# The first matmul of a transformer block as three reduced-precision products: GNN and mixer kernel, one core

## The chip, the cores and the metric

The kernel runs on one core of a Trainium2 chip. The metric is the device time of one execution in microseconds (us). A core has a matmul engine (PE in the profile, its weight loads PEld), a vector engine (DVE), a scalar engine (ACT), a general engine (POOL, which here issues the gathers), and a queue engine for plain DMA (SP). They run their own instruction lists and meet at semaphores only.

## The reference

All sizes: 3125 nodes of 256 features, 100000 edges, four mixer layers with a hidden width of 1024, eight heads.

```python
# graph branch: one message per edge, summed by destination
tmp = jax.nn.relu(jnp.concatenate([h[edge_src], w], axis=1) @ W1.T + b1)
h_N = jax.ops.segment_sum(tmp, edge_dst, num_segments=h.shape[0])
# mixer branch, four layers
for i in range(DEPTH):
    h = _layernorm(x, ln1_g[i], ln1_b[i])
    x = x + _linear_attn(h, Wq[i], Wk[i], Wv[i], Wo[i], bo[i])
    h = _layernorm(x, ln2_g[i], ln2_b[i])
    x = x + (jax.nn.gelu(h @ W1[i] + b1[i], approximate=False) @ W2[i] + b2[i])
# both are added to x; a top-2 mixture of 16 experts follows
```

## The kernel before

The nodes lie in 25 tiles of 125 (T), taken in five groups of five tiles (GT = 5, NG = 5). The mixer has four layers; a layer passes twice over its five groups: a first pass for keys and values, a short middle part (context, queries of group 0), and a second pass, the function `second`, which is where the change lies. So `second` runs 20 times.

The graph branch is woven into the mixer. Its edges are cut into 224 edge steps; one edge step is 500 edges of one block of nodes. In a step POOL has issued four gathers of 125 rows (`G<-P_d`, L426), PE multiplies the edge attributes into two banks (L365), DVE adds the gathered rows in two halves (`z`, L405), ACT takes the relu (`zr`, L373), DVE makes the low part (`zl`, L379) and the one-hot matrix of the next step (`onehot`, L392), and in the next step PE sums by destination with eight float32r products (L357, L358), whose result DVE adds to `agg` (L385). `G` holds two steps. POOL's gathers of a step wait until DVE has read the same half of `G` two steps earlier:

```python
v = nc.gpsimd.snap(ge * (2 * PG) + (j // 2 + 1))
nc.gpsimd.wait_ge(z_done, v)
```

PE, ACT, DVE and POOL each meet the edge steps at fixed places of their own lists; nothing reorders them. A run of `second` holds eight of them, step(0) to step(7), in this order:

- DVE: residual rows and statistics, five normalised tiles `hn` (L1521), step(0), step(1), `normalised(g + 1)`, step(2) to step(4), query rows of the next group (L1465, L1467), step(5), output rows with step(6), the softmax of the queries and step(7) among them.
- ACT: five tiles of `TT` from a bank, scaled and shifted (`features`, L810; a tile is two instructions), step(0), then sixteen gelus (L901: eight values of f, for each a piece of 375 and one of 250 columns), with step(1) to step(4) after f = 0, 2, 4, 6, then the `TT` tiles of the next group (again L810), step(5) and the exponential of the queries (L879).
- PE: transposes of the queries and `M_s` rows, step(0), transposes of `hn` (L1021), then the W1 products (L1156): for each f and piece two float32 matmuls (k = 0, 1), which the trace shows as four instructions; step(1) to step(4) after f = 0, 2, 4, 6; transposes of the next group, its query rows (L1027 with `Wq_s`), step(5), and the W2 rows (L1027 with `hid`) with step(6) and step(7).

Results of the transposes and of W1 go through three banks in turn (`RING`), which ACT empties. `TT` has one spare column after the third tile (`PAD` = 375). The layer's weights are loaded by DMA long before they are used (`wF_in` for W1 and W2).

Of the kernel before, what the change touches and what calls it, by code (L numbers as in the profile page):

```python
# [11 lines left out]
def build(nc, x, src, dst, edge_attr, gnn_W1, gnn_b1, gnn_W2,  # L12
# [8 lines left out]
    T = 125  # L21
    NT = N // T
    GT = 5
# [43 lines left out]
    with ExitStack() as ctx:  # L67
# [26 lines left out]
        Wq_s, Wk_s, Wv_s, Wo_s = (sb(f"W{n}_s", [128, KD, D]) for n in "qkvo")  # L94


        W1_s = sb("W1_s", [128, KD, FF])
        W2_s = sb("W2_s", [128, NF, D])
        lnp = sb("lnp", [128, L * 8])
# [6 lines left out]
        Wst = sb("Wst", [128, 4 * D], bf16)  # L106

        hn = sb("hn", [T, GT, D])
        es = sb("es", [T, GT, D])
        qe = sb("qe", [T, GT, D])  # L110

        inv_tile = over("inv_tile", [T, NT, 2 * MT], bf16)
        PAD = PC[0][1] * T
        TTW = GT * T + 1
        TT = sb("TT", [128, KD, TTW])
        xT_all = over("xT", [128, 2, KD, 128], f32)
        xT_room = sb("xT_room", [128, 2 * KD * 128])
        QT = sb("QT", [128, KD, GT * T])
        V5 = sb("V5", [T, GT, KD, 129])
        eT = sb("eT", [128, KD, GT * T])  # L120
        hid = sb("hid", [128, NF, GT * T])
        M_s = sb("M_s", [128, KD, D])
# [173 lines left out]
        hn_done = sem("hn_done")  # L296
        wA_in, wQ_in, wF_in = sem("wA_in"), sem("wQ_in"), sem("wF_in")

        a_stat, a_aggr, a_mv, a_std, a_rstd = (sem(n) for n in ("a_stat", "a_aggr", "a_mv", "a_std", "a_rstd"))
        b_stat, b_aggr, b_std, b_rstd = (sem(n) for n in ("b_stat", "b_aggr", "b_std", "b_rstd"))  # L300
        l_init, k_max, m_new, nb_done, cd_done, m_cp, corr_done = (sem(n) for n in (
# [488 lines left out]
        def _(act):  # L790
# [51 lines left out]
            with act.Fori(0, L) as l:  # L842
# [37 lines left out]
                uM, rM = l * RING_L + (RING_A + RING_M), l * ROW_L + (ROW_A + ROW_M)  # L880
                edges(l * EG_L + (EG_FIRST + EG_M), 0)
                copy_tile(uM, 0, ctxT[:, :, :], 128)
                q_softmax(rM, l * NG)
                edges(l * EG_L + (EG_FIRST + EG_M), 1)

# [98 lines left out]
        def _(pe):  # L984
# [75 lines left out]
            with pe.Fori(0, L) as l:  # L1060
# [65 lines left out]


                pe.wait_ge(wF_in, l * 32 + 32)
                pe.sem_inc(settle_pe, 1)

                def second(g, last=False):
                    n0, h0 = l * NG + g, l * HN_L + g * (2 * GT) + (2 * NT + GT)
                    u0 = l * RING_L + g * RING_GB + (RING_A + RING_B)
                    r0 = l * ROW_L + g * ROW_GB + (ROW_A + ROW_B)
                    rF = GT if last else 2 * GT
                    step = lambda i: edges(l * EG_L + g * 4 + (EG_FIRST + EG_B + i // PG), i % PG)
                    bias_row = lambda w: (onesb[:, 0:T], brow[:, ds(l * (2 * D) + w * D, D)])
                    pe.wait_ge(q_norm, n0 + 1)
                    for j in range(GT):
                        tile_T(u0 + j, j, qe[:, j, :])  # L1140
                    for j in range(GT):
                        pe.wait_ge(ring_act, u0 + j + 2)
                        row(r0 + j, j, [(QT[:, k, j * T:(j + 1) * T], M_s[:, k, :]) for k in range(KD)] + [bias_row(0)])
                    step(0)
                    for j in range(GT):
                        pe.wait_ge(hn_done, h0 + j + 1)
                        tile_T(u0 + GT + j, GT + j, hn[:, j, :])
                    for f in range(NF):
                        part = slice(128 * f, 128 * f + 128)
                        for pc, (a, b) in enumerate(PC):  # L1150
                            loc = 2 * GT + 2 * f + pc
                            if f == 0:
                                pe.wait_ge(ring_act, u0 + (GT + b + 1))
                            to = slot(u0 + loc, loc)
                            for k in range(KD):
                                ins = pe.matmul(to[:, 0:(b - a) * T], W1_s[:, k, part], TT[:, k, TT_PIECES[pc]],  # L1156
                                                start=k == 0, stop=k == KD - 1)
                            ins.then_inc(ring_full, 1)
                        if f % 2 == 0:
                            step(f // 2 + 1)  # L1160
                    if not last:
                        normalised(h0 + GT, u0 + 2 * GT + 2 * NF, 2 * GT + 2 * NF)
                        queries(u0 + 2 * GT + 2 * NF, r0 + GT, GT)
                    step(5)
                    pe.wait_ge(ring_act, u0 + (2 * GT + 2 * NF + 1))
                    for j in range(GT):
                        if j % 2:
                            step(6 + j // 2)
                        row(r0 + rF + j, rF + j, [(hid[:, f, j * T:(j + 1) * T], W2_s[:, f, :]) for f in range(NF)] + [bias_row(1)])
# [102 lines left out]
        def _(dve):  # L1272
# [127 lines left out]
                dve.wait_ge(a_out[i], len(range(i, AC, AB)) * 48)  # L1400
            dve.wait_ge(xn_out, 16)


            with dve.Fori(0, L) as l:
                dve.wait_ge(a_std, l + 1)
# [75 lines left out]
                                  ALU.mult).then_inc(cn_done, 1)  # L1481
                edges(eM, eM, 0)
                queries(rM, 0, l * NG)
                q_softmax(l * NG)
                dve.wait_ge(rk_done, l + 1)
                for h in range(KD):
# [4 lines left out]
                def second(g, last=False):  # L1491
# [28 lines left out]
                    for j in range(GT):  # L1520
                        dve.tensor_scalar(hn[:, j, :], tile(X, g * GT + j), mv5b[:, j, 0:1], rs5b[:, j:j + 1],  # L1521
                                          ALU.subtract, ALU.mult).then_inc(hn_done, 1)
                    step(0)
                    step(1)
                    if not last:
# [214 lines left out]
```

## Time and profile before

| | us |
|---|---|
| three runs | 2685.7, 2691.92 (median), 2696.36 |
| the profiled execution, its whole time | 2685.7 |
| its span, first to last instruction | 2682.9 |
| mean granted clock of PE | 0.904 of full |

The profile comes from one execution. "Busy" of an engine is the time in which an instruction of it ran; for a matmul it includes the time until its result has landed, so that matmuls that follow each other overlap in the record and their cost in a stream is the distance between starts. In a row with idle time, the releaser is the instruction or DMA whose end came last before the engine went on.

### The profile page before, as it was taken

The numbers are of one execution on the slowest core, as the hardware profiler recorded it, in microseconds if no ns is written. First come the engines' busy times: TensorE is split into PE (matmuls) and PEld (weight loads), VectorE is DVE, ScalarE is ACT, GpSimd is POOL, SyncE is SP. The second block draws the span as 40 slices with busy tenths as digits, with TensorE's granted clock in tenths as the row PEclk, the third lists the DMA queues.
The fourth block names the chain that finished last, engine by engine and source line by source line (L and its number), as shares of the span: only waits on it lengthen the run. The fifth ranks groups of instructions, "written<-read, shape, count | busy, mean of one in ns | idle before, by whom it ended". The sixth has DMA issues, their size and how long they took to land. (4 is left out here: it accounts for less than half of the span.)

```text
span 2682.9 us, 44007 instructions
## 1 busy us (share of the span) xinstructions
PE 2088.6 (78%) x10686; PEld 1673.1 (62%) x10686; DVE 1592.4 (59%) x3709; ACT 1062.4 (40%) x2363; POOL 1338.3 (50%) x1224
## 2 busy tenths in 40 slices
PE   1438788997879888978888897888889775599930
PEld 1326667776667666766666776666667565499930
DVE  3747766675776666667666666776667545411126
ACT  1225434443544444444444443544444233133310
POOL 3144556666456555655555566465556600232245
PEclk9769999998999999989899999989999887699975
DMA  6532222223222222232222224222222312499943
GB/s 163 165 90 52 64 61 66 65 66 96 61 65 71 59 61 58 70 97 58 70 63 61 61 68 106 53 62 59 58 59 67 95 53 72 162 335 331 330 149 94
DMA packets 261104, 261.16 MB, mean 97 GB/s; under 512 B 148507, under 2 KB 193426, under 8 KB 260942
## 3 DMA queue, kind: packets, MB, share of 16 engines
q0 software_dynamic: 124672, 132.82, 20.1%
q1 hardware_dynamic: 132158, 126.66, 15.0%
q14 instruction: 123, 1.01, 0.1%
q8 instruction: 39, 0.64, 0.1%
q10 hardware_dynamic: 4112, 0.03, 0.1%
HBM read 229.85 MB, written 28.39 MB: 96 GB/s over the span
## 5 line engine op out<-in xcount | busy, mean ns | idle before, releaser
L426 POOL DMA_INDIRECT G<-P_d,stage x896 | 1147.9, 1281 | 858.8 <-DVE z L405 566.2
L373 ACT ACTIVATE zr<-z 125x512 fp32r<-125x512 f32 x448 | 275.0, 638 | 519.8 <-DVE z L405 350.5
L405 DVE TENSOR_TENSOR z<-bank,G 125x512 f32<-125x512 f32 x448 | 292.7, 686 | 295.9 <-PE bank L365 181.5
L1156 PE MATMUL bank<-TT,W_s 128*128 128x250 f32 (+1 forms) x1280 | 378.1, 447 | 4.7 <-ACT TT L810 3.7
L1027 PE MATMUL bank<-W_s,hid 128*125 128x256 f32 x1600 | 359.6, 379 | 0.0
L1027 PEld LDWEIGHTS bank<-W_s,hid 128*125 128x125 f32 x1600 | 292.6, 187 | 42.8
L1156 PEld LDWEIGHTS bank<-TT,W_s 128*128 128x128 f32 x1280 | 246.1, 199 | 111.6 <-issue 15.9
L379 DVE SCALAR_TENSOR_TENSOR zl<-z,zr 125x512 fp32r<-125x512 f32 x448 | 288.3, 685 | 38.1 <-ACT zr L373 36.8
L357 PE MATMUL bank<-zr,onehot 125*125 125x256 f32 x896 | 268.2, 332 | 10.9 <-DVE zl L379 10.9
L1021 PE MATMUL bank<-ident,hn 125*128 125x125 f32 x700 | 139.5, 309 | 172.2 <-DVE hn L1368 79.7
L810 ACT ACTIVATE TT<-bank,lnc 128x125 f32<-128x125 f32 x600 | 214.5, 476 | 46.2 <-PE bank L1021 46.2
L358 PE MATMUL bank<-zl,onehot 125*125 125x256 f32 x896 | 227.5, 285 | 0.0
L1021 PEld LDWEIGHTS bank<-ident,hn 125*128 125x128 f32 x700 | 80.1, 149 | 230.1 <-ACT TT L810 54.7
L365 PE MATMUL bank<-Wst,aT 128*125 128x512 bf16 x448 | 142.0, 395 | 74.5 <-DMA aT<-attr_d 56.4
L901 ACT ACTIVATE hid<-bank,b1c 128x375 f32<-128x375 f32 x320 | 162.0, 519 | 95.7 <-PE bank L1156 75.6
L357 PEld LDWEIGHTS bank<-zr,onehot 125*125 125x125 f32 x896 | 171.3, 191 | 35.8 <-issue 14.8
L1514 DVE TENSOR_TENSOR X<-bank,X 125x256 f32 (+1 forms) x200 | 83.5, 423 | 169.8 <-PE bank L1027 105.3
L358 PEld LDWEIGHTS bank<-zl,onehot 125*125 125x125 f32 x896 | 171.7, 192 | 5.3
L1027 PE MATMUL bank<-M_s,QT 128*125 128x256 f32 x400 | 127.9, 458 | 48.4 <-DVE X L1514 48.4
L755 POOL DMA_INDIRECT xs<-zn_d,slot_tok x32 | 30.3, 948 | 246.1 <-DVE slot_tok L1686 172.3
L392 DVE TENSOR_TENSOR onehot<-iota_n,dst_T 125x500 fp32r<-125x500 f32 x224 | 151.3, 676 | 0.0
L1027 PE MATMUL bank<-Wv_s,TT 128*125 128x256 f32 x400 | 102.3, 396 | 37.3 <-DVE V L1440 34.4
(284 smaller groups left out, 3125.2 us busy)
## 6 DMA issues: line engine op xcount, KB each, us to landing
W_s<-in_L_ffn_w SPq DMA_DIRECT2D x64, 512.0 KB
hid<-in_L_ffn_w SPq DMA_DIRECT2D x64, 512.0 KB
G<-P_d,stage POOLq DMA_INDIRECT x896
W_s<-in_L_mix_W SPq DMA_DIRECT2D x8, 1024.0 KB
aT<-attr_d SPq DMA_DIRECT2D x224, 31.2 KB
slot_out<-yo SPq DMA_DIRECT2D x32, 128.0 KB
slot_out<-eT SPq DMA_DIRECT2D x32, 128.0 KB
X<-in_x SPq DMA_DIRECT2D x5, 625.0 KB
```

Source lines behind the costliest of these rows:

```text
L357: nc.tensor.matmul(sum_bank[0:T, 0:D], onehot[:, s, i, :], zr[:, s, i // 2, cols], start=i == 0, stop=False)
L358: ins = nc.tensor.matmul(sum_bank[0:T, 0:D], onehot[:, s, i, :], zl[:, i // 2, cols], start=False, stop=i == ST - 1)
L373: nc.scalar.activation(zr[:, s, k, :], z[:, k, :], ACT.Relu).then_inc(r_done, 1)
L379: nc.vector.scalar_tensor_tensor(zl[:, k, :], z[:, k, :], 0.0, zr[:, s, k, :].bitcast(f32), ALU.max, ALU.subtract).then_inc(lo_done, 1)
L392: nc.vector.tensor_tensor(onehot[:, s, :, :], iota_n[0:ET, :].unsqueeze(1).to_broadcast([ET, ST, T]), dst_T[:, ds(e * ST, ST)].unsqueeze(2 ...
L405: nc.vector.tensor_tensor(z[:, k, :], edge_bank[k][0:ET, :], G[:, ST * s + 2 * k:ST * s + 2 * k + 2, :].rearrange("p j d -> p (j d)"), ALU ...
L426: nc.gpsimd.indirect_dma_start(G[:, j, :], None, P_d[:, :], bass.IndirectOffsetOnAxis(ap=stage[s][:, j:j + 1], axis=0)).then_inc(g_in[j], 16)
L810: ins = act.activation(TT[:, k, tt_cols(j)], RING[loc % 3][:, 128 * k:128 * k + T], ACT.Identity, bias=shift(k), scale=gain(k))
L901: act.activation(hid[:, f, a * T:b * T], RING[loc % 3][:, 0:(b - a) * T], ACT.Gelu, bias=b1c[:, f:f + 1]).then_inc(ring_act, 1)
L1021: ins = pe.transpose(to[:, 128 * k:128 * k + parts], rows[:, 128 * k:128 * k + 128], ident[0:parts, 0:parts])
L1027: ins = pe.matmul(to[0:parts, 0:cols], a, b, start=i == 0, stop=i == len(products) - 1)
L1156: ins = pe.matmul(to[:, 0:(b - a) * T], W1_s[:, k, part], TT[:, k, TT_PIECES[pc]], start=k == 0, stop=k == KD - 1)
```

## The change

The W1 product is split by hand. Activations and weights are each cut into a high part in float32r and a rest, also float32r, and three products are summed in the same bank: high by high, rest of the activations by high weights, high activations by rest of the weights.

- DVE makes `TTh` (a copy of `TT` cast to float32r) and `TTl` (`TT` minus `TTh`, written in place over `TT`), tile by tile, in `second` between the five `hn` tiles and step(0): five pairs of a copy and a subtraction, each pair waiting for ACT's tile of `TT` (`ring_act`).
- PE waits for `tt_lo` in place of `ring_act` ahead of f = 0, and issues for each f and piece six float32r matmuls in place of two float32 ones. The piece of 375 columns becomes 376, with the spare column.
- Once in a layer, in the middle part, ACT writes the high part of W1 (`W1_h`, two copies of 128x1024, into room that `es` and `eT` use in the first pass), and DVE the rest in place (`W1_l`, two subtractions of 128x1024), between the query rows and the softmax of the queries.

```diff
@@ ACT, middle part of a layer
                 copy_tile(uM, 0, ctxT[:, :, :], 128)
+                act.wait_ge(wF_in, l * 32 + 32)
+                act.sem_inc(settle_act, 1)
+                for k in range(KD):
+                    act.activation(W1_h[k][:, :], W1_s[:, k, :], ACT.Copy).then_inc(wF_hi, 1)
                 q_softmax(rM, l * NG)
@@ PE
                 pe.wait_ge(wF_in, l * 32 + 32)
+                pe.wait_ge(wF_lo, l * 2 + 2)
@@ PE, second
                             if f == 0:
-                                pe.wait_ge(ring_act, u0 + (GT + b + 1))
+                                pe.wait_ge(tt_lo, n0 * GT + (b + 2))
                             to = slot(u0 + loc, loc)
+                            cols = slice(0, PAD + 1) if pc == 0 else TT_PIECES[1]
                             for k in range(KD):
-                                ins = pe.matmul(to[:, 0:(b - a) * T], W1_s[:, k, part], TT[:, k, TT_PIECES[pc]],
-                                                start=k == 0, stop=k == KD - 1)
+                                for i, (w, t) in enumerate(((W1_h[k][:, part], TTh), (W1_h[k][:, part], TTl), (W1_l[:, k, part], TTh))):
+                                    ins = pe.matmul(to[:, 0:cols.stop - cols.start], w, t[:, k, cols],
+                                                    start=k == 0 and i == 0, stop=k == KD - 1 and i == 2)
@@ DVE
+            def rest(of, low, high):
+                return dve.tensor_tensor(low, of, high.bitcast(f32), ALU.subtract)
@@ DVE, middle part of a layer
                 queries(rM, 0, l * NG)
+                for k in range(KD):
+                    dve.wait_ge(wF_hi, l * 2 + k + 1)
+                    rest(W1_s[:, k, :], W1_l[:, k, :], W1_h[k][:, :]).then_inc(wF_lo, 1)
                 q_softmax(l * NG)
@@ DVE, second
                         dve.tensor_scalar(hn[:, j, :], tile(X, g * GT + j), mv5b[:, j, 0:1], rs5b[:, j:j + 1],
                                           ALU.subtract, ALU.mult).then_inc(hn_done, 1)
+                    for j in range(GT):
+                        cols = tt_cols(j)
+                        dve.wait_ge(ring_act, u0 + GT + j + 2)
+                        dve.tensor_copy(TTh[:, :, cols], TT[:, :, cols]).then_inc(tt_hi, 1)
+                        dve.wait_ge(tt_hi, n0 + j + 1)
+                        rest(TT[:, :, cols], TTl[:, :, cols], TTh[:, :, cols]).then_inc(tt_lo, 1)
                     step(0)
                     step(1)
```

How the lists change. DVE in `second`, the place between the normalised tiles and the `z` of step(0) (line numbers of each list are those of its own file, so L1521 before is L1543 after and L405 is L411). Before:

```order
L1517 RECIPROCAL rs5b<-std5b 125x5
L1521 TENSOR_SCALAR hn<-X,mv5b,rs5b 125x256 x5
L388 ISA
L388 REGISTER_ALU
L388 TENSOR_LOAD blk_row
L388 ISA x2
```

After:

```order
L1539 RECIPROCAL rs5b<-std5b 125x5
L1543 TENSOR_SCALAR hn<-X,mv5b,rs5b 125x256 x5
L1547 ISA
L1548 CAST TTh<-TT 128x2x125
L1421 TENSOR_TENSOR TTl<-TT,TTh 128x2x125
L1547 REGISTER_ALU
L1548 CAST TTh<-TT 128x2x125
L1421 TENSOR_TENSOR TTl<-TT,TTh 128x2x125
```

Five such pairs now stand in DVE's list ahead of everything of step(0). PE in `second`, the W1 products of f = 0. Before:

```order
L1156 MATMUL bank<-TT,W_s 128x375 x2
L1153 REGISTER_ALU
L1011 REGISTER_ALU
L1156 MATMUL bank<-TT,W_s 128x250 x2
L364 ISA
L365 MATMUL bank<-Wst,aT 125x512
```

After:

```order
L1170 MATMUL bank<-TTh,W_h 128x376
L1170 MATMUL bank<-TTl,W_h 128x376
L1170 MATMUL bank<-TTh,W_l 128x376
L1170 MATMUL bank<-TTh,W_h 128x376
L1170 MATMUL bank<-TTl,W_h 128x376
L1170 MATMUL bank<-TTh,W_l 128x376
L1164 REGISTER_ALU
L1021 REGISTER_ALU
L1170 MATMUL bank<-TTh,W_h 128x250
```

Two matmuls became six; a row of the list counts a float32 matmul once, where the trace has two instructions for it.

## Rows read from the trace of the kernel before

**Rows 1.** The page: busy time, share of the span and instructions of each engine.

```profile
span 2682.9 us, 44007 instructions
PE 2088.6 (78%) x10686; PEld 1673.1 (62%) x10686; DVE 1592.4 (59%) x3709; ACT 1062.4 (40%) x2363; POOL 1338.3 (50%) x1224
```

**Rows 2.** Groups by line and shape: busy us, mean ns | idle before, releasers.

```profile
L426 POOL DMA_INDIRECT G<-P_d,stage x896 | 1147.9, 1281 | 858.8 <-DVE z L405 566.2 <-issue 292.7
L405 DVE TENSOR_TENSOR z<-bank,G 125x512 f32<-125x512 f32 x448 | 292.7, 686 | 295.9 <-PE bank L365 181.5 <-DMA G<-P_d,stage 90.1 <-issue 23.9
L1156 PE MATMUL bank<-TT,W_s 128*128 128x375 f32 x640 | 247.4, 511 | 4.7 <-ACT TT L810 3.7
```

**Rows 3.** Timeline of POOL, one group: start us, us [idle <-releaser].

```profile
1518.14 1.22 POOL L426 DMA_INDIRECT G<-P_d,stage  x1 [16.51 <-DVE z L405]
1519.67 1.21 POOL L426 DMA_INDIRECT G<-P_d,stage  x1 [0.31 <-issue]
...
1536.39 1.48 POOL L426 DMA_INDIRECT G<-P_d,stage  x1 [0.31 <-issue]
```

**Rows 4.** Timeline of DVE, the same group.

```profile
1514.91 1.70 DVE L1521 TENSOR_SCALAR hn<-X,mv5b,rs5b 125x256 f32 x5
1516.53 1.28 DVE L405 TENSOR_TENSOR z<-bank,G 125x512 f32<-125x512 f32 x2
...
1540.98 0.69 DVE L405 TENSOR_TENSOR z<-bank,G 125x512 f32<-125x512 f32 x1 [1.27 <-DMA G<-P_d,stage]
```

**Rows 5.** Timeline of ACT, the same group.

```profile
1515.85 3.57 ACT L810 ACTIVATE TT<-bank,lnc 128x125 f32<-128x125 f32 x10 [1.20 <-PE bank L1021]
...
1541.71 0.63 ACT L373 ACTIVATE zr<-z 125x512 fp32r<-125x512 f32 x1 [1.33 <-DVE z L405]
...
1543.05 3.58 ACT L810 ACTIVATE TT<-bank,lnc 128x125 f32<-128x125 f32 x10
```

**Rows 6.** Timeline of PE, the same group.

```profile
1512.60 0.28 PE L357 MATMUL bank<-zr,onehot 125*125 125x256 f32 x1
1512.72 0.28 PE L358 MATMUL bank<-zl,onehot 125*125 125x256 f32 x1
...
1523.06 4.37 PE L1156 MATMUL bank<-TT,W_s 128*128 128x375 f32 x16
1527.27 0.59 PE L365 MATMUL bank<-Wst,aT 128*125 128x512 bf16 x2
...
1544.87 5.24 PE L1027 MATMUL bank<-Wq_s,TT 128*125 128x256 f32 x20
```

**Rows 7.** Groups of DVE by line and shape, for the price of an element.

```profile
L1565 DVE COPY V<-agg 125x1280 f32 x3 | 2.5, 817 | 0.0
L1521 DVE TENSOR_SCALAR hn<-X,mv5b,rs5b 125x256 f32 x80 | 27.3, 409 | 0.6
L392 DVE TENSOR_TENSOR onehot<-iota_n,dst_T 125x500 fp32r<-125x500 f32 x224 | 151.3, 676 | 0.0
L1475 DVE TENSOR_TENSOR qe<-qe,qr 125x1280 f32<-125x1280 f32 x20 | 29.8, 1492 | 0.7
```

**Rows 8.** Timeline of PE around an idle stretch, and the clock granted behind it.

```profile
1502.47 1.03 PE L1027 MATMUL bank<-M_s,QT 128*125 128x256 f32 x4
...
1507.29 2.07 PE L1027 MATMUL bank<-M_s,QT 128*125 128x256 f32 x4 [3.69 <-DVE X L1514]
```

**Rows 9.** Windows, busy us of the engines, then the granted clock (PEclk).

```profile
1507.19:1510.60 3.41, 3.31 (x8) 2.58 (x9) 1.47 (x5) 0.00 (x0) 0.00 (x0) 0.50 0.01 2
1520.84:1544.80 23.96, 22.91 (x111) 17.14 (x110) 16.80 (x31) 15.52 (x31) 18.56 (x17) 1.00 0.35 85
```

**Rows 10.** Timeline of DVE and ACT, middle part of a layer.

```profile
1283.78 1.49 DVE L1471 TENSOR_REDUCE qs<-qe 125x40 f32<-125x1280 f32 x1 [1.42 <-ACT qe L879]
...
1282.48 1.27 ACT L879 ACTIVATE qe<-qe 125x1280 f32<-125x1280 f32 x1 [8.56 <-DVE qe L1467]
```

**Rows 11.** Timeline of DVE, last group of a layer, which has no query rows.

```profile
1607.10 0.69 DVE L405 TENSOR_TENSOR z<-bank,G 125x512 f32<-125x512 f32 x1 [2.54 <-DMA G<-P_d,stage]
```

More of the change, by code:

```diff
@@ L94, in build @@
         Wq_s, Wk_s, Wv_s, Wo_s = (sb(f"W{n}_s", [128, KD, D]) for n in "qkvo")
+        W1_l = over("W1_l", [128, KD, FF], f32r)
         W1_s = sb("W1_s", [128, KD, FF])
@@ L108, in build @@
         hn = sb("hn", [T, GT, D])
+        W1_h1 = over("W1_h1", [128, FF], f32r)
         es = sb("es", [T, GT, D])
@@ L114, in build @@
         TTW = GT * T + 1
+        TTl = over("TTl", [128, KD, TTW], f32r)
         TT = sb("TT", [128, KD, TTW])
         xT_all = over("xT", [128, 2, KD, 128], f32)
-        xT_room = sb("xT_room", [128, 2 * KD * 128])
+        TTh = sb("TTh", [128, KD, TTW], f32r)
         QT = sb("QT", [128, KD, GT * T])
         V5 = sb("V5", [T, GT, KD, 129])
+        W1_h0 = over("W1_h0", [128, FF], f32r)
+        W1_h = [W1_h0, W1_h1]
         eT = sb("eT", [128, KD, GT * T])
@@ L297, in build @@
         wA_in, wQ_in, wF_in = sem("wA_in"), sem("wQ_in"), sem("wF_in")
+        tt_hi, tt_lo, wF_hi, wF_lo = (sem(n) for n in ("tt_hi", "tt_lo", "wF_hi", "wF_lo"))
         a_stat, a_aggr, a_mv, a_std, a_rstd = (sem(n) for n in ("a_stat", "a_aggr", "a_mv", "a_std", "a_rstd"))
@@ L1401, in _ @@
             dve.wait_ge(xn_out, 16)
+            for part in (TTh, TTl):
+                dve.tensor_copy(part[:, :, PAD:PAD + 1], ident[:, 0:KD].unsqueeze(2)).then_inc(tt_lo, 1)
+            def rest(of, low, high):
+                return dve.tensor_tensor(low, of, high.bitcast(f32), ALU.subtract)
             with dve.Fori(0, L) as l:
```

## The prediction

> **What bounds the kernel now.** I read the page first. PE is busy for 78% of the span and no other engine for more than 59% [rows 1], which invites the reading that a cheaper W1 product shortens the kernel by what it saves. The groups by line speak for a second bound: DVE's `z` waited 90.1 us in total for the landing of gathers, and POOL, which issues them, has 292.7 us of issue time between its instructions beside 1147.9 busy, and waited 566.2 us for `z` [rows 2]. So POOL and DVE hold each other, and the question is where in `second` that happens. I then read one group of `second` (hn at 1514.91) in the timelines of POOL, DVE, ACT and PE.
>
> POOL stands idle for 16.51 us, until the first half of step(0)'s `z`; its first gather starts at 1518.14, the next one 1.53 later (1.22 busy, 0.31 issue), and from there it never waits for work: the twelfth gather, the last that step(4) needs, starts at 1536.39 [rows 3]. That is 11 intervals of 1.53 and a staging copy. It ends at 1537.87, and the second half of step(4)'s `z` starts at 1540.98, released by the landing, 3.1 later [rows 4]. From `z` of step(0) at 1516.53 to that half are 24.45 us. I looked at the same two instructions in all 20 groups: the distance is 24.3 to 25.2 us in each, with PE early or late. This is a chain of DVE, POOL and DMA with no matmul in it, and its start is set by when DVE reaches step(0).
>
> What hangs on its end: ACT's `zr` of step(4) at 1541.71 waited for that `z`; behind it in ACT's list stand the gelus of f = 7 and, from 1543.05, the `TT` tiles of the next group [rows 5], without which PE cannot begin the query rows at 1544.87 [rows 6]. From the query rows on PE is dense to the end of the group. The last group of each layer has no query rows, and there the halves of steps 5 to 7 wait for landings too (one of three stands) [rows 11]. So the end of every group moves with `z` of step(0).
>
> **The W1 products.** Before, 16 instructions (two values of f) take from 1523.06 to 1527.27, 4.21 us [rows 6]; a group has 64, 16.8 us, the 20 groups 337. After, a group has 96: 8 f by 2 k by 3 products, 48 with 376 columns and 48 with 250. The trace has a float32r product of 256 columns, starts 0.12 apart [rows 6], 0.47 ns a column. By that rate 376 columns cost 0.17 and 250 cost 0.12, 13.9 us a group; were part of the 0.12 a fixed sum, 376 would be nearer 0.16, 13.4. I take 13.5, a saving of 3.3 us a group, 66 in all, if it reached the end. There is no float32r product of under 256 columns in the trace, so the 250-column half is open: at worst it runs as the float32 pair does, 0.42, which is a rival below.
>
> By the Trainium skill (FP8 and Floating Point Precision, TensorE Precision Notes) a true FP32 product takes four passes of the array and a reduced-precision one reads each value once; three passes for four would save a quarter, 4.2 us a group, and on that alone the kernel would come out 84 us faster. The row agrees roughly for 256 columns (0.12 against 0.42), but neither says where the time is bound.
>
> **The pairs on DVE ahead of step(0).** Five copies and five subtractions, 250 elements a partition. Two-source operations: 500 elements 676 ns, 1280 elements 1492 [rows 7], so 1.046 ns an element and 153 fixed; 250 take 0.415. For the copy the trace has two neighbours: a copy of 1280 elements in 817 ns [rows 7], 0.519 ns an element over the same 153, gives 0.28; a scalar operation of 256 elements in 409 [rows 7] gives 0.40. I take 0.28, as the row of a copy. With an allowance of 0.03 for the hand-over between them (an estimate) a pair is 0.73, at most 0.85.
>
> The Trainium skill (VectorE: DVE Perf Modes, The perf-mode tier table) has an fp32 copy within SBUF at two elements a cycle and a two-tensor operation at one. The copy's row and the subtraction's agree; whether it also holds for a copy that rounds to float32r no row shows. With the rule a group loses 3.8 us, without it 4.4.
>
> The start: `hn` ends at 1516.61 [rows 4]. ACT writes ten instructions from 1515.85 to 1519.42 [rows 5], so the first tile is there at 1516.7 and each next one 0.69 later. ACT is thus a shade quicker than DVE. Five pairs from 1516.7 end at 1520.35 with 0.73, at 1520.95 with 0.85. `z` of step(0) moves from 1516.53 by 3.8 us (to 4.4; no less than 3.6, the last tile of ACT at 1519.42 and one pair behind it). Queued behind the pairs are step(0) and with it POOL's gathers, which were idle for 16.51 us and now for about 20.
>
> **What else moves.** PE starts W1 when three tiles are split, at about 1519, 0.8 us later than at present, and then gains 3.3 us, but ends up waiting: for `zl` of step(3) and, after f = 7, for the banks that ACT empties behind step(4). About 6 us a group of PE's time turn idle between 1519 and 1549. This has a price of its own: after 3.69 us of idling, four matmuls took 2.07 instead of 1.03 [rows 8], with a granted clock of 0.50 (the lower level) for 3.41 us [rows 9], and full clock in the 24 us of W1 [rows 9]. If such a stretch falls on the query rows it costs up to 1.7 us (half of 3.41), if it falls into waiting, nothing. I take 0.7 for the 16 groups with query rows, 11 us; bounds 0 and 27.
>
> Middle part, four times: DVE waited 1.42 us for the exponential after the query rows [rows 10]. The two subtractions of 1024 elements cost 153 + 1071 ns each, 2.45 together; they cover that wait and run over by 1.0, 4 us in all (0 to 10). ACT's two copies, about 1.06 each by the exponential's 1.27 for 1280 elements, lie in its 8.56 us of idling [rows 10]: nothing. The wait for W1's DMA is long past.
>
> **The sum.** 20 × 3.8 = 76, 11 for the clock, 4 for the middle part: 91 us. From the profiled execution's 2685.7 (span 2682.9 and 2.8 around it) this gives 2777. That execution is the quickest of the three runs; the median is 6.2 above, so I say 2778 for a middle run. By the bounds: 20 × 3.6 = 72 gives 2758, and 20 × 4.4 + 27 + 10 = 125 gives 2811. The 66 us of W1 don't enter, since all of it lies beside the gather chain.
>
> **Rivals.**
>
> - A: PE's own list sets the group and the chain of gathers has room. Then PE starts W1 0.8 later and is 3.3 quicker: 2.5 a group, 50 in all, less the 4 of the middle part: 2640. For it: PE's 78%, and 181.5 us in which `z` waited for PE against 90.1 for the landings [rows 2]. Against it: the first half of a step's `z` can wait for PE while its second half waits for the landing, as at 1540.98 [rows 4], and it is the second that all else follows. It needs at least 3.8 us of slack in a chain that shows none.
> - B: both partly true, such that the saving and the delay cancel to within 0.7 us a group: about 2690. It would need gathers that are issued or land faster once PE is less busy; POOL's 1.53 a gather does not depend on PE.
> - C: the float32r products of 250 columns run at the float32 pair's 0.42. Then W1 takes 48 × 0.42 + 48 × 0.165 = 28.1 us a group and PE becomes the bound: from 1519 on, with four edge steps of 1.4, it ends about 11.5 us later than now, 230 in all, with the middle part 2920. It decides from the point where a product of 250 columns costs over about 0.25. For it: no row shows one. Against: the product of 256 columns at 0.12 is six columns away.
>
> **How the numbers follow.** My forecast 0.79, A 0.07, B 0.05, C 0.09. A run of this kernel tells a change from none beyond about 0.5%, 13 us. Faster is A, 0.07; same is B, 0.05; slower is the forecast and C, 0.88. The forecast's own range is 2758 to 2811; since the clock term is soft on both sides and a share of the chance lies outside, I widen it to 2740 to 2830.
>
> **What would show it.** Right: in every group the first gather starts about 3.8 us later behind `hn` than the 1.5 of now; the distance from `z` of step(0) to the second half of `z` of step(4) stays at 24.3 to 25.2; POOL's idle time before that gather grows to about 20; PE's idle time grows and lies in the stretch of W1 and before the query rows; PE's rows for W1 show starts 0.16 to 0.17 and 0.12 apart; a group's period grows from 71.8 to some 76. Wrong: copies over 0.40 or subtractions over 0.42 (the size); a distance of `z` halves under 24 (the chain, A or B); starts of 250-column products over 0.25 apart (C); half clock across the W2 rows (the clock term).

## The result

| | us |
|---|---|
| before, 4 runs | 2685.7 to 2696.36, median 2691.26 |
| after, 4 runs | 2782.27 to 2791.03, median 2785.86 |
| ratio | 1.0353, 95% interval 1.0324 to 1.0383 |
| forecast | 2778, range 2740 to 2830 |

The kernel became 3.5% slower, 94.6 us by the medians. The profiled execution of after (2791.72 us, span 2790.0) is its slowest and that of before the quickest of its runs, so the two traces stand 107 us apart, and the account below is of those 107.

The page of the changed kernel, against [rows 1]:

```profile
span 2790.0 us, 45625 instructions
PE 2085.0 (75%) x11326; PEld 1754.3 (63%) x11326; DVE 1670.2 (60%) x3919; ACT 1058.9 (38%) x2371; POOL 1349.3 (48%) x1224
```

PE has 640 matmuls more and is busy for slightly less in a longer span. Groups by line, to be read against [rows 2]; the last row is one of the six kinds of product (three terms, two widths) that took the place of the float32 one:

```profile
L411 DVE TENSOR_TENSOR z<-bank,G 125x512 f32<-125x512 f32 x448 | 295.7, 686 | 364.6 <-DMA G<-P_d,stage 224.7 <-PE bank L371 102.2 <-issue 37.5
L432 POOL DMA_INDIRECT G<-P_d,stage x896 | 1164.2, 1299 | 952.1 <-DVE z L411 678.8 <-issue 273.3
L1170 PE MATMUL bank<-TTh,W_h 128*128 128x376 f32 x320 | 118.7, 371 | 20.6 <-DVE TTl L1421 20.6
```

The wait of `z` for landings went from 90.1 to 224.7 us, its wait for PE from 181.5 to 102.2: it is now more often the gathers that are late, and less often PE. POOL's wait for `z` grew by 113 us. One group in the timelines, first DVE (L1543 is `hn`, L411 is `z`), against [rows 4]:

```profile
1579.98 1.71 DVE L1543 TENSOR_SCALAR hn<-X,mv5b,rs5b 125x256 f32 x5
1581.76 0.29 DVE L1548 CAST TTh<-TT 128x250 fp32r<-128x250 f32 x1
1582.08 0.42 DVE L1421 TENSOR_TENSOR TTl<-TT,TTh 128x250 fp32r<-128x250 f32 x1
1582.45 0.29 DVE L1548 CAST TTh<-TT 128x250 fp32r<-128x250 f32 x1
...
1584.86 0.42 DVE L1421 TENSOR_TENSOR TTl<-TT,TTh 128x250 fp32r<-128x250 f32 x1
1586.18 1.29 DVE L411 TENSOR_TENSOR z<-bank,G 125x512 f32<-125x512 f32 x2 [0.91 <-issue]
...
1611.55 0.69 DVE L411 TENSOR_TENSOR z<-bank,G 125x512 f32<-125x512 f32 x1 [2.71 <-DMA G<-P_d,stage]
```

The pairs are 0.69 us apart and end at 1585.27; `z` of step(0) starts 0.91 later, and the second half of step(4)'s at 1611.55, 25.37 us behind it and again released by a landing. POOL in the same group, against [rows 3]; the last row is the twelfth gather:

```profile
1587.80 1.70 POOL L432 DMA_INDIRECT G<-P_d,stage  x1 [21.66 <-DVE z L411]
1589.81 1.21 POOL L432 DMA_INDIRECT G<-P_d,stage  x1 [0.31 <-issue]
...
1607.09 1.21 POOL L432 DMA_INDIRECT G<-P_d,stage  x1 [0.31 <-issue]
```

POOL idles 21.66 us for 16.51 and is then as dense as before. PE in the same group, against [rows 6]:

```profile
1591.37 0.34 PE L1170 MATMUL bank<-TTh,W_h 128*128 128x376 f32 x1
1591.55 0.33 PE L1170 MATMUL bank<-TTl,W_h 128*128 128x376 f32 x1
...
1592.40 0.28 PE L1170 MATMUL bank<-TTh,W_h 128*128 128x250 f32 x1
1592.51 0.28 PE L1170 MATMUL bank<-TTl,W_h 128*128 128x250 f32 x1
...
1599.47 0.38 PE L1170 MATMUL bank<-TTh,W_h 128*128 128x250 f32 x1 [2.09 <-ACT hid L911]
...
1613.42 0.79 PE L1031 MATMUL bank<-ident,hn 125*128 125x125 f32 x4 [3.20 <-ACT hid L911]
...
1615.64 6.12 PE L1037 MATMUL bank<-Wq_s,TT 128*125 128x256 f32 x20
```

The products cost 0.17 and 0.115 (starts six apart), as forecast. What PE saves there it spends in front of gelus that stand behind `zr` in ACT's list. The query rows then take 6.12 us for 5.24, and the window over their start shows why (columns as in [rows 9]; the clock is the last but two):

```profile
1614.73:1618.14 3.41, 3.20 (x10) 2.46 (x9) 0.52 (x2) 2.46 (x8) 1.98 (x4) 0.50 0.18 52
```

The same milestones for all kernels of this study, means over the 16 groups of a kernel that have query rows, in us, read from the start and end times of the timelines. `z0` is the start of step(0)'s `z` after the end of `hn`, "chain" from there to the second half of step(4)'s `z`, "q" the start of the query rows after the end of `hn` and their length, "M" the length of the `M_s` rows of the next group, "period" from one `hn` to the next.

| kernel | median us | z0 | chain | q | q length | M | period |
|---|---|---|---|---|---|---|---|
| before | 2691 | -0.1 | 24.6 | 28.4 | 5.2 | 9.5 | 70.8 |
| after | 2786 | 4.5 | 25.1 | 33.6 | 6.0 | 8.3 | 75.5 |
| e1 no pairs | 2712 | -0.1 | 24.5 | 28.5 | 6.6 | 9.5 | 72.2 |
| e2 pairs alone | 2807 | 4.5 | 25.1 | 33.7 | 6.4 | 8.6 | 76.6 |
| e3 load first | 2783 | 3.6 | 25.2 | 32.8 | 6.2 | 9.0 | 75.5 |
| e4 pairs inside | 2723 | -0.1 | 26.4 | 30.3 | 6.2 | 8.2 | 72.3 |
| e5 half, before | 2578 | -0.1 | 23.9 | 28.6 | 5.2 | 5.1 | 66.6 |
| e6 half, after | 2595 | 4.5 | 17.9 | 26.7 | 5.2 | 7.8 | 67.7 |
| e7 half, no pairs | 2514 | -0.1 | 21.0 | 25.3 | 5.2 | 5.1 | 63.3 |
| e8 early, before | 2774 | -13.1 | | 28.1 | 5.2 | 13.0 | 75.4 |
| e9 fourth product | 2691 | -0.1 | 24.7 | 29.2 | 5.2 | 9.1 | 71.1 |
| e10 later, before | 2681 | -0.1 | | 26.6 | 5.2 | 9.8 | 70.8 |
| e11 later, after | 2739 | 4.5 | | 29.3 | 5.2 | 8.5 | 72.1 |
| e12 later, two pieces | 2669 | -0.1 | | 26.2 | 5.2 | 9.2 | 69.6 |

The account of the 107 us: 16 periods by 4.75 are 76 (`z0` 4.6, chain 0.5, query rows 0.8, `M_s` rows -1.2; the rest is under 0.1). From the last group's `hn` to the first of the next layer, three times, 23 in all (about 4.5 each up to the last W2 row, 0.75 for the middle part, and about 3 between the last W2 row and the first key product, -0.4, 3.9 and 5.9 in the three; the rest of the stretch is some 2.5 shorter in all). The end of the kernel after the last `hn` is 7 longer, its start 1.

Two of these terms, the -1.2 and the 3, lie where DVE's list turns back to the start of a loop. Behind the branch DVE stands still, and no instruction or landing that the profile shows releases it. In the group ahead of the one shown:

```profile
1567.25 0.17 DVE L1371 COPY mvA<-mv 125x10 f32 x1 [0.24 <-DVE mv L1356]
1570.75 0.76 DVE L1536 TENSOR_TENSOR X<-bank,X 125x256 f32 x2 [3.32 <-issue]
```

PE's `M_s` rows wait for this `X`. Of four groups with query rows three have such a turn behind them. In that time the trace has packets of 8 KB on a queue that carries instructions: two in each such turn of before, one in each of after. From the end of `mvA` to `X` it is 3.6 us before and 2.5 after in the mean of the 16 groups. At the turn of a layer it is two packets before and three after, and DVE's next instruction comes 5.2 us behind the branch before and 7.5 after (means of three), which is 2.4 of the 3 us above. That the packets are what DVE waits for is inferred from their place in time; no run tests it.

### The profile page after: what moved, and what is told of

Read it like the earlier page. It is cut to its first block and busy times, and to the rows that moved or that the text cites. A ratio compares the mean times of both kernels' runs of the same rounds, so it can differ in the third digit from the quotient of the medians.

```text
span 2790.0 us, 45625 instructions
## 1 busy us (share of the span) xinstructions
PE 2085.0 (75%) x11326; PEld 1754.3 (63%) x11326; DVE 1670.2 (60%) x3919; ACT 1058.9 (38%) x2371; POOL 1349.3 (48%) x1224
## 5 line engine op out<-in xcount | busy, mean ns | idle before, releaser
L432 POOL DMA_INDIRECT G<-P_d,stage x896 | 1164.2, 1299 | 952.1 <-DVE z L411 678.8
L411 DVE TENSOR_TENSOR z<-bank,G 125x512 f32<-125x512 f32 x448 | 295.7, 686 | 364.6 <-DMA G<-P_d,stage 224.7
L363 PE MATMUL bank<-zr,onehot 125*125 125x256 f32 x896 | 278.4, 340 | 16.2 <-DVE zl L385 15.6
L1170 PE MATMUL bank<-TTh,W_h 128*128 128x250 f32 (+1 forms) x640 | 217.3, 339 | 84.5 <-ACT hid L911 63.9
L364 PE MATMUL bank<-zl,onehot 125*125 125x256 f32 x896 | 237.6, 294 | 0.0
L363 PEld LDWEIGHTS bank<-zr,onehot 125*125 125x125 f32 x896 | 179.7, 201 | 49.8 <-issue 33.7
L1170 PE MATMUL bank<-TTl,W_h 128*128 128x250 f32 (+1 forms) x640 | 209.3, 327 | 0.0
L1170 PE MATMUL bank<-TTh,W_l 128*128 128x250 f32 (+1 forms) x640 | 208.8, 326 | 0.0
L1170 PEld LDWEIGHTS bank<-TTh,W_h 128*128 128x128 f32 x640 | 131.9, 206 | 102.3 <-ACT hid L911 75.9
L364 PEld LDWEIGHTS bank<-zl,onehot 125*125 125x125 f32 x896 | 180.6, 202 | 5.2
L911 ACT ACTIVATE hid<-bank,b1c 128x375 f32<-128x375 f32 x320 | 151.7, 517 | 22.4 <-PE bank L1170 19.1
```

Source lines behind the costliest of these rows:

```text
L363: nc.tensor.matmul(sum_bank[0:T, 0:D], onehot[:, s, i, :], zr[:, s, i // 2, cols], start=i == 0, stop=False)
L364: ins = nc.tensor.matmul(sum_bank[0:T, 0:D], onehot[:, s, i, :], zl[:, i // 2, cols], start=False, stop=i == ST - 1)
L411: nc.vector.tensor_tensor(z[:, k, :], edge_bank[k][0:ET, :], G[:, ST * s + 2 * k:ST * s + 2 * k + 2, :].rearrange("p j d -> p (j d)"), ALU ...
L432: nc.gpsimd.indirect_dma_start(G[:, j, :], None, P_d[:, :], bass.IndirectOffsetOnAxis(ap=stage[s][:, j:j + 1], axis=0)).then_inc(g_in[j], 16)
L911: act.activation(hid[:, f, a * T:b * T], RING[loc % 3][:, 0:(b - a) * T], ACT.Gelu, bias=b1c[:, f:f + 1]).then_inc(ring_act, 1)
L1170: ins = pe.matmul(to[:, 0:cols.stop - cols.start], w, t[:, k, cols], start=k == 0 and i == 0, stop=k == KD - 1 and i == 2)
```

## Experiments: which list sets the group

The theory of the prediction, G, is the chain of gathers from step(0); the rival P is PE's own list.

**e1**, the pairs taken out:

```diff
-                    for j in range(GT):       # the five pairs on DVE in second
-                        ...
-                        features(u0 + GT + j, GT + j, j, lambda k: ln_col(2, k), lambda k: ln_col(3, k))
+                        features(u0 + GT + j, GT + j, j, lambda k: ln_col(2, k), lambda k: ln_col(3, k), to=TTh)
-   ((W1_h[k][:, part], TTh), (W1_h[k][:, part], TTl), (W1_l[:, k, part], TTh))
+   ((W1_h[k][:, part], TTh), (W1_h[k][:, part], TTh), (W1_l[:, k, part], TTh))
```

> The changed kernel without the ten DVE instructions a group (the five pairs of copy and subtraction): ACT writes its tiles straight into TTh as float32r, and all three products of W1 read TTh, so the low part of the activations is left out of the result; the six float32r matmuls and the middle part stay. Theory G (the chain of gathers, from z of step(0) to z of step(4), sets the group): z of step(0) is back where it stood, the quicker W1 product is hidden beside the gathers, time 2690 to 2710, about that of the kernel before. Rival P (PE's own list sets the group): the 66 us that W1 saves are seen, about 2630.

Measured 2712.1 us (2707.45 to 2716.93) against 2691.25 of before, measured beside it, ratio 1.0080 (1.0061 to 1.0099). W1 on PE is 3.3 us a group cheaper and the kernel is no quicker; it is even 21 us slower. One group, DVE:

```profile
1529.43 1.28 DVE L411 TENSOR_TENSOR z<-bank,G 125x512 f32<-125x512 f32 x2
...
1553.87 0.69 DVE L411 TENSOR_TENSOR z<-bank,G 125x512 f32<-125x512 f32 x1 [2.56 <-DMA G<-P_d,stage]
```

24.44 us between the two, as in [rows 4], the second half again released by a landing. Over the 16 groups the query rows start at 28.5 for 28.4: the 3.3 us have gone into waiting. That is G, and P is out. The upper end of the expectation was just missed, which led to e9.

**e2**, the pairs alone:

```diff
 # after, with the float32 product from TT and W1_s put back, the middle part of the split removed, and
-                        rest(TT[:, :, cols], TTl[:, :, cols], TTh[:, :, cols]).then_inc(tt_lo, 1)
+                        rest(TT[:, :, cols], TTh[:, :, cols], TTh[:, :, cols]).then_inc(tt_lo, 1)
-                                pe.wait_ge(tt_lo, n0 * GT + (b + 2))
+                                pe.wait_ge(ring_act, u0 + (GT + b + 1))
```

> The kernel before with the ten DVE instructions a group alone: the five pairs run on DVE ahead of step(0), but PE multiplies in float32 from TT as before, and the middle part has no splitting of W1. The output is the reference's. Theory G: z of step(0) moves by 4.5 us in each of 20 groups, time 2775 to 2790, like the whole change. Rival P: PE waits for nothing new in W1, so little changes, 2692 to 2710. If the clock that falls in PE's idle time were a large part, it would be less than with the whole change, since PE has more work beside the gathers: about 2765.

2807.16 us (2801.01 to 2808.96), ratio 1.0419 (1.0399 to 1.0440). All of the loss is there without a single new matmul, and 21 us beyond the whole change. `z0` and chain are those of after to 0.1 us, as G has it; the surplus lies in the query rows (6.4 for 6.0) and the `M_s` rows (8.6 for 8.3) and in what follows them, where I had expected less, not more, of the lower clock. PE idles less between `hn` and the query rows than in after (4.9 us a group for 7.9), but 2.4 to 2.8 us of it in one piece just ahead of them, and 2.7 us of the query rows are then at half clock for 1.9. The total of idle time does not tell which rows it slows.

**e3**, the register load ahead of the pairs:

```diff
+                    reg0 = block_of(eg(0) * PG - 1)
                     for j in range(GT):       # the five pairs
                         ...
-                    step(0)
+                    edges(eg(0), eg(0), 0, reg=reg0)
```

> The changed kernel with one thing moved: the read of step(0)'s block number from blk_row into a register stands ahead of the five pairs on DVE, not behind them. In the changed kernel's trace z of step(0) starts 0.91 us behind the last subtraction, for issue alone. Theory G with the read as the cause of the 0.91: z of step(0) comes 0.8 us earlier in 20 groups, 16 us, so about 2770. Rival: the 0.91 is that of the semaphore waits and register work behind it, and nothing moves, 2786.

2783.1 us (2770.33 to 2791.94), ratio 1.0326 (1.0286 to 1.0365), not distinguishable from after; the expected 16 us lie just inside the interval. The cause of the 0.91 was right, as DVE's timeline shows:

```profile
1580.83 0.42 DVE L1424 TENSOR_TENSOR TTl<-TT,TTh 128x250 fp32r<-128x250 f32 x1
1581.21 1.29 DVE L412 TENSOR_TENSOR z<-bank,G 125x512 f32<-125x512 f32 x2
```

The gap is gone, `z0` is 0.94 earlier, the query rows start 0.9 earlier, and in the profiled execution the period is the same 75.5. There the gain is given back, 0.7 in the `M_s` rows, whose groups read, first e3, then after:

```profile
L1040 PE MATMUL bank<-M_s,QT 128*125 128x256 f32 x400 | 130.6, 465 | 37.2 <-DVE X L1539 37.2
```

```profile
L1037 PE MATMUL bank<-M_s,QT 128*125 128x256 f32 x400 | 119.3, 434 | 37.5 <-DVE X L1536 37.5
```

In e3 3.4 us of a group's `M_s` rows fall in a stretch of half clock, in after 1.7 (means over the 16 groups). Whether that is chance of this one profile or goes with the earlier start stays open, and so does whether some of the gain arrives in other executions: the times are too wide to say.

**e4**, the pairs inside step(0), behind `z` and `agg`:

```diff
             if not first:
                 dve_acc(ge - 1, reg)
+            if between is not None:
+                between()                     # the five pairs
             dve_low(ge, s)
```

> The changed kernel with the five pairs moved into step(0) on DVE: z of step(0) and the addition to agg come first, then the pairs, then zl and the one-hot matrix. Before, DVE idled 1.83 us at that place for ACT's zr. Theory G: POOL's gathers start as early as before, the distance to z of step(4) stays about 24.5, so the time is 2692 to 2712 although all the work of the change is done. Rival P or rival D (the cost is DVE's added work itself, wherever it stands): the 3.5 us a group remain, 2755 to 2786.

2723.15 us (2719.57 to 2727.55), ratio 1.0110 (1.0091 to 1.0129). The same instructions as after, 63 us quicker, for one change of place: the work on DVE is not the price, its place ahead of `z` is. The time lies 11 above the expectation's upper end. `z` of step(1) now comes at 7.6 us behind `hn` for 5.6 in before, since zl and the one-hot matrix wait for the pairs, and POOL's gathers of step(3) are due at 7.6: the chain grew to 26.4.

## Experiments: the gathers out of the way

**e5, e6, e7**, every second gather left out, on before, after and e1:

```diff
-                for j in range(PG * ST):
+                for j in range(0, PG * ST, 2):
-                for j in (ST * s + 2 * k, ST * s + 2 * k + 1):
+                for j in (ST * s + 2 * k,):
-                                        G[:, ST * s + 2 * k:ST * s + 2 * k + 2, :].rearrange("p j d -> p (j d)"),
+                                        G[:, ST * s + 2 * k:ST * s + 2 * k + 1, :].to_broadcast([ET, 2, D]),
```

> The kernel before with every second gather left out: POOL issues two of the four gathers of an edge step, and DVE adds each gathered row twice, so half of the messages are wrong and every other instruction is as before. The reference point for e6 and e7. Theory G: the chain of gathers needs about 12 instead of 24.5 us, step(4) no longer waits for a landing, the 20 groups are set by PE, and the last groups of a layer lose their waits in steps 5 to 7; 2620 to 2670. Rival P: gathers hardly matter, 2680 to 2692.

> The changed kernel with every second gather left out, in the same way as e5. Theory G: the delay of z of step(0) no longer passes through the gathers to the end of the group, so most of the 94 us between changed and before is gone: e6 stands within 30 us of e5, on either side, with DVE's own list (pairs and five steps, about 27 us a group) as the next bound. Rival D (DVE's added work itself is the price): e6 is still 70 to 90 us above e5.

> e1 (float32r products, no pairs on DVE) with every second gather left out as in e5. Theory G: with the gathers out of the way the quicker W1 product is seen for the first time, e7 is 40 to 66 us below e5. Rival (the W1 product was never quicker in the stream of PE, or the lower clock takes it back): e7 within 15 us of e5.

Measured 2578.39 (2576.77 to 2580.72), 2594.85 (2593.5 to 2595.83) and 2513.78 us (2510.3 to 2522.84), against 2687.95 of before, measured beside them. The groups of `z` in e5 and e7:

```profile
L405 DVE TENSOR_TENSOR z<-bank,G 125x512 f32<-125x512 f32 x448 | 288.7, 686 | 229.2 <-PE bank L365 205.3 <-issue 19.3 <-DMA G<-P_d,stage 4.3
```

```profile
L411 DVE TENSOR_TENSOR z<-bank,G 125x512 f32<-125x512 f32 x448 | 288.5, 685 | 170.8 <-PE bank L371 125.5 <-issue 40.1 <-DMA G<-P_d,stage 4.6
```

The waits for landings are down to 4 us from 90.1 [rows 2]. e7 is 64.6 us under e5, and its query rows start 3.3 us a group earlier: this is the saving of the W1 product, 66 in the prediction's working, seen whole once nothing covers it. e5's own query rows start no earlier than those of before (28.6 for 28.4, with 5.5 us of the stretch ahead of them at half clock for 2.7). With the gathers out of the way PE's list ends about where the gathers did: the chain was last, but PE was close behind.

At the query rows the pairs cost 5.1 us with all gathers (33.6 in after, 28.5 in e1) and 1.5 with half of them (26.7 in e6, 25.3 in e7). In e6 they still delay `z` of step(0) by 4.5, but step(4) waits for PE, and not for a landing:

```profile
1460.72 1.29 DVE L411 TENSOR_TENSOR z<-bank,G 125x512 f32<-125x512 f32 x2 [0.85 <-issue]
...
1478.19 1.29 DVE L411 TENSOR_TENSOR z<-bank,G 125x512 f32<-125x512 f32 x2 [1.39 <-PE bank L371]
```

The times alone would mislead here. e6 differs from e7 by the pairs alone and is 81 us slower; after differs from e1 in the same way and is 74 slower. The sums are alike, but the places are not. Of the 4.3 us a group between e6 and e7, 1.5 lie ahead of the query rows and 2.7 in the `M_s` rows, behind DVE's stand at the turn of the loop, which e6 has and e7 has not. First e6, then e7:

```profile
1376.41 0.17 DVE L1372 COPY mvA<-mv 125x10 f32 x1 [0.24 <-DVE mv L1357]
1379.68 0.42 DVE L1537 TENSOR_TENSOR X<-bank,X 125x256 f32 x1 [3.09 <-issue]
```

```profile
1329.89 0.17 DVE L1373 COPY mvA<-mv 125x10 f32 x1 [0.24 <-DVE mv L1358]
1330.62 0.42 DVE L1538 TENSOR_TENSOR X<-bank,X 125x256 f32 x1 [0.55 <-PE bank L1038]
```

In e5 and e7 no packet of instructions falls into these turns, and the page of the profile counts 64 and 63 on that queue (q14) in all, for 123 in before and in e6. Leaving out gathers also leaves out waits in DVE's list: the trace has 275 instructions of DVE a group in e5 and e7, 289 in e6, and 279 to 293 in the kernels with all gathers. So the stand goes with the length of DVE's list and not with the number of gathers, as e6 has half of them and the stand; no run tests that by itself. As an estimate, without the 2.7 us (43 us in 16 groups) e6 would lie some 26 us below e5, a gain, where the same change costs 95 us with all gathers. And e5 came out well below its expected range for this reason: of its 110 us under before, 4.4 us a group, 70 in all, are `M_s` rows (5.1 for 9.5), which I had left out; the rest lies in the start of the kernel (12), the three turns of a layer (16) and the end (8).

**e8**, step(0) ahead of the `M_s` rows in all three lists, on before:

```diff
+                    step(0)
                     for j in range(GT):
                         pe.wait_ge(ring_act, u0 + j + 2)
                         row(r0 + j, j, ...)
-                    step(0)
```

> The kernel before with step(0) of the edges moved up in all three lists of second: on PE from behind the M_s rows to ahead of them, on ACT from behind the TT tiles to behind the QT copies, on DVE from behind hn to ahead of the residual rows. Every instruction stays, and the output is the reference's. Theory G: POOL's idle 16.5 us become about 8, the chain of gathers ends well before it is needed, so the landing waits in steps 1 to 4 go; PE, at 16.8 us of W1, then sets the group, and DVE's step(0), 3.7 us, now stands before hn where PE waits for it: 2660 to 2700. Rival P: the move only delays hn, 20 times 2 to 3.5 us, 2735 to 2760.

2773.96 us (2764.84 to 2779.4), ratio 1.0319 (1.0299 to 1.0338): much slower, my expectation missed, the rival's form nearly right and its size exceeded. `z` of step(0), and with it the first gather, comes 13 us earlier against the end of `hn`, but the `M_s` rows stretch from 9.5 to 13.0, of which 6.8 at half clock for 2.8, as DVE is busy with the step when PE wants its banks emptied. And the query rows start only 0.3 earlier: the gathers of step(3) need `z` of step(1), which did not move. An early start of a chain is worth nothing if its second link stays.

## Experiments: the clock, and a version that beats both

**e9**, e1 with more matmuls:

```diff
-   (W1_l[:, k, part], TTh))
+   (W1_l[:, k, part], TTh), (W1_l[:, k, part], TTh))
```

> e1 (no pairs on DVE, products from TTh alone) with a fourth float32r product per f, piece and k added, low weights once more by TTh: 128 float32r matmuls a group for 96, 4.5 us more of PE work, which brings W1 back to about the 16.8 us that the float32 product takes. As in e1 the result isn't the reference's. Theory H (e1's 21 us over the kernel before are the lower granted clock on the query rows, after PE has idled beside the gathers): with the idle time filled the query rows run at full clock, their stretch falls from 6.6 to 5.3 us, and the kernel with more work is quicker than e1, 2688 to 2700. Rival (the 21 us are the middle part and other work of the split): 2712 or more.

2690.96 us (2684.06 to 2702.24) against 2693.81, ratio 0.9994 (0.9980 to 1.0009). 640 matmuls more than e1, and 21 us quicker. PE before and in the query rows, first in e1, then in e9:

```profile
1555.74 0.79 PE L1031 MATMUL bank<-ident,hn 125*128 125x125 f32 x4 [3.02 <-ACT hid L911]
...
1557.87 6.43 PE L1037 MATMUL bank<-Wq_s,TT 128*125 128x256 f32 x20
```

```profile
1543.49 5.24 PE L1037 MATMUL bank<-Wq_s,TT 128*125 128x256 f32 x20
```

In e1, 3.25 us of a group's query rows lie in stretches of half clock (the window after 1558 has a mean of 0.78), in e9 none. In every kernel of the table with q length 5.2 there are none, and in each with more there are 1.9 to 3.3. e1's 21 us are thus accounted for: saved work beside a wait turned into idle time, and the idle time went with a slower clock where PE is needed (the query rows are 1.35 us longer, 22 in 16 groups; half of the 3.25 us would be 26). The split's middle part stands in e9 too, and its trace shows the same 0.75 us a layer for it as that of after; that e9 is level with before does not price it, as the stretch of W1 is not the same (query rows at 29.2 for 28.4). The Trainium skill (TensorE: Matmul & The Clock Gate, Why this matters for your kernels) advises against idle gaps of PE between bursts of matmuls; the trace agrees, with the 3.02 us above. In e9 matmuls that nobody needs are the cheaper filling.

**e10, e11, e12**, steps 4 to 7 moved back in the three lists (PE's shown), on before, on after, and on after with the pairs in two pieces inside step(0):

```diff
-                        if f % 2 == 0:
+                        if f % 2 == 0 and f < NF - 2:
                             step(f // 2 + 1)
...
-                    step(5)
+                    step(4)
...
-                        if j % 2:
-                            step(6 + j // 2)
+                        if j in (1, 3, 4):
+                            step({1: 5, 3: 6, 4: 7}[j])
```

> The kernel before with the edge steps 4 to 7 of second moved back in all three lists: no step after f = 6; step(4) where step(5) stood (behind the query rows), step(5) ahead of output row 1, step(6) ahead of row 3, step(7) ahead of row 4. All work stays, the output is the reference's. Theory G: the gate before the next group's TT tiles is z of step(3), at 17 us, in place of step(4) at 24.5; the group is then PE's, query rows start about 2 us earlier, 2650 to 2685. Rival (the gathers then hold the group at steps 5 to 7 instead): 2690 to 2720.

> The changed kernel with the same four steps moved back as in e10, the pairs left ahead of step(0). Theory G: the second half of z of step(3) is at 22.5 us there and W1 is 3.3 us shorter on PE, query rows start at 27 to 28 in place of 33.6, so of the 94 us most is gone, 2670 to 2710. Rival: the gathers hold later steps, 2750 or more.

> As e11, and the splitting of the activations made in two pieces (375 and 250 columns: two copies and two subtractions a group for five and five) and put inside step(0), behind z and agg, where DVE waited for ACT's zr. The output is the reference's. Theory G: both bounds are out of the way, z of step(0) at its old place and the gate at step(3), so the 66 us of W1 show in part, 2620 to 2665, below the kernel before and below e10. Rival: DVE's list or the gathers take it, as slow as e10 or slower.

e10: 2680.72 us (2675.23 to 2685.77), ratio 0.9955 (0.9937 to 0.9974). Its query rows start 1.8 earlier, as expected, but step(4) now stands behind them: from their end to the `M_s` rows it is 24.6 us for 23.2. In the profiled execution, e10's slowest, nothing of the gain is left (period 70.8 in both), so the trace does not show where the 13 us of the medians lie. e11: 2738.52 (2724.73 to 2751.27), 1.0178 (1.0126 to 1.0229), between its two expectations. e12: 2668.92 (2664.5 to 2676.62), 0.9905 (0.9882 to 0.9928), 4 us above the expected range. DVE in e12, where before had 1.83 us of waiting for `zr`:

```profile
1513.61 1.28 DVE L412 TENSOR_TENSOR z<-bank,G 125x512 f32<-125x512 f32 x2
1514.81 0.41 DVE L391 TENSOR_TENSOR agg<-bank,agg 125x256 f32 x1
1515.15 0.55 DVE L1553 CAST TTh<-TT 128x750 fp32r<-128x750 f32 x1
1515.74 0.94 DVE L1425 TENSOR_TENSOR TTl<-TT,TTh 128x750 fp32r<-128x750 f32 x1
1516.60 0.41 DVE L1553 CAST TTh<-TT 128x500 fp32r<-128x500 f32 x1
1517.05 0.68 DVE L1425 TENSOR_TENSOR TTl<-TT,TTh 128x500 fp32r<-128x500 f32 x1
1517.64 1.29 DVE L385 SCALAR_TENSOR_TENSOR zl<-z,zr 125x512 fp32r<-125x512 f32 x2
```

Two pieces take 2.6 us where five pairs take 3.5. e12 computes the full product, is 25 us (0.95%) quicker than the kernel before and 4.2% quicker than the change as it was made (2668.92 by 2785.86). Of its gain over before, about half is the order of the steps alone (e10, 13 us). The other 12 are what is left of W1's 66: the query rows start 0.3 us earlier than in e10 and the `M_s` rows are 0.6 shorter. The trace shows where the rest went. The pairs stand behind `z` and `agg`, so W1 starts 3.1 us behind `hn` for 1.6, and PE waits 1.9 us a group for `TTl`, which e10 does not; and up to the query rows it runs 6.7 us at half clock for 4.0, half of which, 1.4, is lost (an estimate). Together these are about the 3.3 us that the products save.

## Why the prediction came out, and which steps of it did not

- **The bound, right.** That the group hangs on POOL's gathers from `z` of step(0) was read from [rows 3] to [rows 6] and is shown by e1 (cheaper matmuls, no gain), e2 (the loss without the matmuls), e4 (the same work elsewhere, 63 us less) and by the start of the query rows in e5 to e7. The times of e5 to e7 show it less clearly than they seem to, as DVE's loop turns changed with them. PE's list was closer behind than the prediction's working tells (28.6 for 28.4 in e5).
- **The W1 products, right.** 0.17 and 0.115 us, 13.8 us a group for 13.5; 64.6 us of saving in e7 against e5 for 66 worked out. Rival C is refuted by the starts in the trace.
- **The pairs, right in size, short by one term.** Five pairs took 3.5 for 3.65, and the copy that rounds took 0.29 us, as the plain copy's row had given (0.28). But `z` of step(0) moved by 4.6, not 3.8. Missing was the 0.91 us of issue behind the last subtraction: a load of a register that before ran ahead while DVE computed `hn`, and now stood behind semaphore waits. e3 removes it.
- **"The distance stays at 24.3 to 25.2", nearly.** It went to 24.5 to 25.4, 0.5 more on average. More gathers took over 1.4 us to issue (194 of 896 for 161); the first of the group above is one, 1.70 for 1.22. Why is open.
- **The clock and the `M_s` rows, wrong as a term of the sum.** I took +0.7 a group for the clock and nothing for the `M_s` rows. The query rows cost +0.8, with 1.9 us at half clock for none, and this mechanism is real (e1 and e9 put it at 21 us). The `M_s` rows came out 1.2 shorter, -0.4 together. Of the 1.2, their own half clock accounts for 0.55 (1.7 us for 2.8, an estimate by half); the rest goes with DVE's shorter stand at the loop's turn, 2.5 us for 3.6, for which the prediction had no term.
- **The middle part.** 1.0 us a layer forecast, 0.75 read from the trace in each of three layers, from the end of the query rows to the first `M_s` row. The clock changes the query rows of that part by as much from layer to layer.
- **Left out:** about 3 us at each turn of a layer, 2.4 of them DVE's longer stand behind its branch, and 7 at the end, 4.5 of which are the last group's own delay.

That the sum of 91 came so near the 94.6 is partly luck: the delay of `z` and the chain were put 0.8 and 0.5 us a group too low, clock and `M_s` rows together 1.1 too high, and these offset each other. Expectations stated after the result missed as well: e1, e2, e4 and e12 came out above their ranges (by 2, 17, 11 and 4 us) and e5 42 below its own, e3's 16 us are not seen, and e8 went the other way.

## What to carry to other kernels

Before making an engine's work cheaper, look for the chain that its stage waits for last, and ask what the cheaper form puts ahead of that chain's first link: here 3.5 us of vector work on an engine that was busy for 59% of the time left a net loss of 95 us, and the same work behind `z` of the same step one of 32. A half of a step that waits for a landing, however short its waits look in the total, can be what everything else follows. When work is saved beside a wait, move the wait too (e12), or the saving becomes idle time and may come back as a lower clock. And an experiment that takes work out also shortens a list: compare the milestones and not the times alone, or e6 against e7 reads as a price that the gathers have no part in.

## What the runs showed of the hardware that I had not expected

- Float32r products of 376 and 250 columns start 0.17 and 0.115 us apart, with a weight load each, 0.46 ns a column in both: 250 columns are no dearer than 376.
- An added 640 matmuls made a kernel 21 us quicker (e9 against e1): the query rows ran at full clock throughout, where in e1 3.25 us of them a group were at half.
- A register load behind a chain of semaphore waits cost DVE 0.91 us that had been hidden when the five instructions of `hn` stood ahead of it (after against e3).
- DVE stood 2.7 to 4.7 us behind the branch at the turn of its loop over groups in twelve of the kernels, with one or two packets of 8 KB of instructions in that time, and 0.2 us in the two kernels without them (e5, e7).
- In the profile of e3 a saving of 0.94 us a group left the period unchanged; 1.7 us more of the `M_s` rows were at half clock.
